# A shorter chain for the layer norms, statistics taken from the output bank, and two moves of work in the second mixer group

### What is the reference?

```python
def _ffn(hidden, Wr, br, W1, b1, W2, b2, ln_w, ln_b):
    logits = x @ Wr.T + br
    topk_vals, topk_idx = jax.lax.top_k(logits, 2)
    topk_w = jax.nn.softmax(topk_vals, axis=-1)
    for e in range(8):
        cw = jnp.sum(topk_w * (topk_idx == e), axis=-1)
        y = jax.nn.gelu(x @ W1[e].T + b1[e], approximate=False) @ W2[e].T + b2[e]
        out = out + cw[:, None] * y
    z = out + x
    z = (z - mu) * jax.lax.rsqrt(var + 1e-12) * ln_w + ln_b
    return z

def _attn(x, ...):
    x1 = x @ w1_w.T + w1_b
    x_conv = _silu(_depthwise_conv(x1, conv_w))
    x_ssm = _ssm(x_conv, A, B_ssm, C_ssm, D_ssm)
    v = _silu(x @ v1_w.T + v1_b)
    return x_ssm * v @ w2_w.T + w2_b

x = x + 0.5 * _ffn(_layernorm(x), ...)
x = x + _attn(_layernorm(x), ...)
x = x + 0.5 * _ffn(_layernorm(x), ...)
```

### What does the change do?

The chain that turns the statistics into scale and offset gets fewer instructions: it works on the variance times 128 and takes the reciprocal root from one integer instruction and one polynomial in two factors. The statistics of x2 (run 2) are taken by VectorE from the PSUM bank of the output product instead of from `resid`, and ScalarE's copy of the bank to `resid` waits for them. ScalarE applies all four quads of ("a", 1). The rank product of run 2 comes one gate product earlier on TensorE, and the third opening product of group 0's output comes after two turns.

```diff
-                first = units(g, ("aT", (0, 1)), ("v", (0,)), ("aT", (2,)), ("v", (1,))) + [("ranks", 2)]
-                first += units(g, ("aT", (3,)), ("conv", (1,)), ("v", (2, 3)))
+                first = units(g, ("aT", (0, 1)), ("v", (0,))) + [("ranks", 2)]
+                first += units(g, ("aT", (2,)), ("v", (1,)), ("aT", (3,)), ("conv", (1,)), ("v", (2, 3)))
...
             def copy_mixed(g, k):
                 key = ("o", g, k)
                 wait_unit(act, key)
+                act.wait_ge(mixed_measured, k + 1)
...
             wait_unit(act, ("o", 0, 3))
+            apply_norm(("a", 1), 0)
             apply_norm(("a", 1), 1)
...
-                for k in (0, 1, 2):
-                    if g == 0:
-                        start_project(g, k)
+                if g == 0:
+                    start_project(g, 0)
+                    start_project(g, 1)
                 turn_gated(g, 0)
                 turn_gated(g, 1)
+                if g == 0:
+                    start_project(g, 2)
                 project(g, 0)
...
             gate_product(1, 0)
+            ranks(2)
             turn_normed("aT", 1, ("a", 1), 2)
             gate_product(1, 1)
-            ranks(2)
...
+            def measure_mixed(k):
+
+                key = ("o", 0, k)
+                wait_unit(dve, key)
+                for i in range(4):
+                    ins = nc.vector.bn_stats(st[:, 0, 4 * k + i, :], bank(key)[:, i * D:(i + 1) * D])
+                ins.then_inc(mixed_measured, 1)
+                dve.wait_ge(mixed_measured, k + 1)
...
-                settle(nc.vector.scalar_tensor_tensor(t, t, 0.25, t, ALU.mult, ALU.mult))
-
-                settle(nc.vector.scalar_tensor_tensor(spread, spread, 1.0 / D, t, ALU.mult, ALU.add))
-
-                settle(nc.vector.tensor_scalar(t.bitcast(I32), spread.bitcast(I32), 1, None, ALU.arith_shift_right))
-                nc.vector.tensor_scalar(spread, spread, -0.5, None, ALU.mult)
-                settle(nc.vector.tensor_scalar(scale.bitcast(I32), t.bitcast(I32), -1.0, float(0x5F3759DF),
+                settle(nc.vector.scalar_tensor_tensor(t, t, D / 4, t, ALU.mult, ALU.mult))
+
+                settle(nc.vector.tensor_tensor(spread, spread, t, ALU.add))
+
+                settle(nc.vector.tensor_scalar(scale.bitcast(I32), spread.bitcast(I32), -0.5, float(0x5F37642F),
                                                ALU.mult, ALU.add))
                 settle(nc.vector.tensor_tensor(t, scale, scale, ALU.mult))
+                nc.vector.tensor_scalar(scale, scale, RSQRT_LEAD * D ** 0.5, None, ALU.mult)
                 settle(nc.vector.tensor_tensor(t, t, spread, ALU.mult))
-                nc.vector.tensor_scalar(spread, spread, 2.25, None, ALU.mult)
-                settle(nc.vector.scalar_tensor_tensor(t, t, 5.0 / 3.0, t, ALU.add, ALU.mult))
-                settle(nc.vector.scalar_tensor_tensor(scale, t, 1.25, scale, ALU.add, ALU.mult))
-                settle(nc.vector.tensor_tensor(t, scale, scale, ALU.mult))
-                nc.vector.tensor_scalar(scale, scale, 1.5, None, ALU.mult)
-                settle(nc.vector.tensor_tensor(t, t, spread, ALU.mult))
-                settle(nc.vector.scalar_tensor_tensor(scale, t, 1.5, scale, ALU.add, ALU.mult))
+                (first_1, first_0), (second_1, second_0) = RSQRT_FACTORS
+                nc.vector.scalar_tensor_tensor(spread, t, first_1, t, ALU.add, ALU.mult)
+                settle(nc.vector.scalar_tensor_tensor(t, t, second_1, t, ALU.add, ALU.mult))
+                settle(nc.vector.scalar_tensor_tensor(scale, spread, first_0, scale, ALU.add, ALU.mult))
+                settle(nc.vector.scalar_tensor_tensor(scale, t, second_0, scale, ALU.add, ALU.mult))
                 return nc.vector.scalar_tensor_tensor(offset, middle, -1.0, scale, ALU.mult, ALU.mult)
...
-            measure(("x", 2), 0, 1, 2, 3)
+            for k in range(QUADS):
+                measure_mixed(k)
...
             find_two_norms(("x", 2), ("a", 1), LN_EPS_BLOCK)
-            apply_norm(("a", 1), 0)
             choose(2)
```

### What did one profiled run look like?

The page is one execution under the profiler, slowest core; times in us unless marked ns, Lnnn a source line. Parts: engine busy times, 40 slices in busy tenths (PEclk is TensorE's granted clock), DMA queues, the critical chain, the costliest instruction groups (busy, mean ns, idle before and its releaser), DMA issues.

```text
span 479.0 us, 13103 instructions
## 1 busy us (share of the span) xinstructions
PE 356.6 (74%) x4711; PEld 338.0 (71%) x4711; DVE 382.4 (80%) x1083; ACT 290.1 (61%) x395; POOL 288.6 (60%) x295
## 2 busy tenths in 40 slices
PE   8891079999999970499979998979999999910000
PEld 8361068999999970398868988979999999910000
DVE  4898948999988988984878755869876689876876
ACT  4755809888788853262175852678888888805120
POOL 6077778771077765786040477757770477757771
PEclk9565579999999996599987999799999999975555
DMA  7954934755465741111000011156564575622321
GB/s 285 393 160 77 361 96 116 143 154 118 102 132 141 146 110 50 51 41 55 1 1 1 19 56 49 56 106 134 148 151 111 118 150 140 124 74 92 114 77 55
DMA packets 85888, 53.97 MB, mean 113 GB/s; under 512 B 56514, under 2 KB 77250, under 8 KB 85314
## 3 DMA queue, kind: packets, MB, share of 16 engines
q1 hardware_dynamic: 77636, 36.35, 28.3%
q0 software_dynamic: 8192, 16.79, 14.1%
HBM read 16.38 MB, written 26.25 MB: 89 GB/s over the span
## 4 chain that ended last, share of the span: by engine, by line
PE 36%; DVE 26%; POOL 12%; issue 11%; DMA 8%; ACT 4%; DVEq 2%; SPq 0%; POOLq 0%; ACTq 0%
POOL slot_x L543 7%; POOL stage L559 5%; PE y_ps L955 4%; PE z_ps L938 4%; PE z_ps L940 4%; PE z_ps L939 4%; PE y_ps L956 4%; PE y_ps L957 4%; DVE tile_y L1414 3%; DMA slot_y<-tile_y 3%; DVE st L1186 3%; DVE xn L1512 3%; DVE W L1395 2%; DMA stage<-slot_y,slots 2%; PE z_ps L892 1%
## 5 line engine op out<-in xcount | busy, mean ns | idle before, releaser
L559 POOL DMA_INDIRECT stage<-slot_y,slots x128 | 139.7, 1092 | 85.1 <-issue 83.9
L543 POOL DMA_INDIRECT slot_x<-halves,slots x128 | 135.8, 1061 | 77.6 <-DVE halves L1257 39.7
L703 ACT ACTIVATE hid<-z_ps,scales 128x1024 f32<-128x1024 f32 x80 | 87.2, 1090 | 37.6 <-PE z_ps L940 33.1
L1403 DVE SCALAR_TENSOR_TENSOR split_buf<-hid,scales,split_buf 128x1024 f16<-128x1024 f32 x40 | 51.3, 1282 | 22.6 <-ACT split_buf L707 21.2
L1403 DVE SCALAR_TENSOR_TENSOR turned<-hid,scales,turned 128x1024 f16<-128x1024 f32 (+1 forms) x40 | 49.1, 1228 | 12.6 <-ACT turned L707 7.8
L938 PE MATMUL z_ps<-tile_x,W 128*128 128x128 f16 x320 | 55.6, 219 | 3.3 <-DMA tile_x<-slot_x 3.3
L955 PE MATMUL y_ps<-W,split_buf 128*128 x320 | 55.7, 219 | 2.5 <-DVE split_buf L1403 2.0
L956 PE MATMUL y_ps<-W,split_buf 128*128 x320 | 55.7, 219 | 0.0
L957 PE MATMUL y_ps<-W,split_buf 128*128 x320 | 55.7, 219 | 0.0
L939 PE MATMUL z_ps<-tile_x,W 128*128 128x128 f16 x320 | 55.6, 219 | 0.0
L940 PE MATMUL z_ps<-tile_x,W 128*128 128x128 f16 x320 | 55.6, 219 | 0.0
(11 more groups left out here) (277 smaller groups left out, 1079.2 us busy)
## 6 DMA issues: line engine op xcount, KB each, us to landing
slot_y<-tile_y SPq DMA_DIRECT2D x76, 128.0 KB
slot_x<-tile_y SPq DMA_DIRECT2D x2, 2560.0 KB, 9.3
resid<-in_x SPq DMA_DIRECT2D x8, 256.0 KB, 9.9
stage<-in_W1T SPq DMA_DIRECT2D x1, 2048.0 KB, 14.2
stage<-in_W2T SPq DMA_DIRECT2D x1, 2048.0 KB, 18.4
slot_x<-halves,slots POOLq DMA_INDIRECT x128
stage<-slot_y,slots POOLq DMA_INDIRECT x128, 2.5
vec<-in_vectors SPq DMA_DIRECT2D x1, 1024.0 KB, 10.2
```

Of the source, the lines that this page charges most:

```text
L543: pool.indirect_dma_start(out=slot_x[g], in_=halves[:, g, j, :], in_offset=None, out_offset=bass.IndirectOffsetOnAxis(ap=slots[:, g, k, j: ...
L559: pool.indirect_dma_start(out=stage[:, g, k, j, :], out_offset=None, in_=slot_y[g], in_offset=bass.IndirectOffsetOnAxis(ap=slots[:, g, k, ...
L703: nc.scalar.activation(hid[:, half, :, rows], z_ps[half][:, :, rows], ACT.Gelu, scale=INV1).then_inc(gelu_done, 1)
L1403: nc.vector.scalar_tensor_tensor(hid_lo[tile.slot][:, :, rows], hid[:, half, :, rows], SH, hid_hi[tile.slot][:, :, rows], ALU.mult, ALU.su ...
```

### What were the times without the change?

| | |
|---|---|
| median of 3 runs | 483.7 us (481.45 to 484.05) |
| profiled execution | 481.14 us, span 479.0 us |
| granted TensorE clock, mean | 0.851 of full |
| TensorE busy | 356.6 us (74%) |
| VectorE busy | 382.4 us (80%), 1083 instructions |
| ScalarE busy | 290.1 us (61%) |
| GpSimd busy | 288.6 us (60%) |
| chain that ended last | PE 36%, DVE 26%, POOL 12%, issue 11%, DMA 8%, ACT 4% |

### Did it help?

Faster: a run takes 1.2% less time than it did.

| | before | after |
|---|---|---|
| median, first comparison | 483.0 us (481.45 to 484.05, 4 runs) | 477.14 us (475.45 to 477.98, 4 runs) |
| ratio, first comparison | | 0.9877 (95% interval 0.9836 to 0.9918) |
| median, second comparison | 482.21 us (11 runs) | 478.16 us (6 runs) |
| ratio, second comparison | | 0.9913 (0.9889 to 0.9938) |
| profiled execution | 481.14 us, span 479.0 | 477.98 us, span 475.8 |

The kernel is faster, by 4.1 us (0.9%) in the comparison with more runs. The norm chain of c of group 0 behind the first tiles, the kernel before, runs from its first start to its last in 3.30 us; the last line is the first of the joint chain of x2 and a1. Columns: start us, busy us.

A forecast was written before the change was run, and what follows sets the result against it. The profiled execution was taken as one chain, with VectorE's norm chains on it at four places. 2.8 us from these plus 2.1 us at the scatter gave 4.9 us off 483.7 us, 478.8; predicted 479.0 us, range 476.8 to 481.8.

The forecast's parts named there:

- 2.8 us for the chain at four places: Norm chain on VectorE: 19 instructions become 15, saving 0.7 us each time, four times on the path.
- 2.1 us for the moves at the scatter: Scatter of x2: of choose's 2.6 us earlier start, 2.1 us reach the scatter, as ScalarE's halves of x2 hold the split.
- the first place: First norm of x, which places the slots that release the first scatter: shorter chain saves 0.7 us.
- Four places on the path: VectorE's norm chains: first norm of x, c and a of group 0, the last part; 0.7 us each, 2.8 us together.
- x3's norm: Ahead of the second tiles: TensorE and VectorE gain 0.7 us from it, helping the tiles follow the earlier scatters.
- 0.85 us up to the joint chain: Before x2's scatter: bank statistics and earlier turns win 0.85 us up to the chain of x2 and a1.
- Choose 2.6 us earlier, the scatter 2.1 us: Behind the joint chain: choose starts 2.6 us earlier; ScalarE's halves of x2 hold the split, so 2.1 us reach the scatter.
- The scatters pass the gain on to the tiles: Second tiles: the 32 scatters pass on 2.1 us, since the first tile had waited 1.47 us for its load.
- The strongest way to the other side: Held copies of x and group 1's mixer push TensorE past the scatters' end: some 4 us lost, 485 us; slower 0.04.

### Why was the prediction right, and where a step of it missed?

**The time.** 479.0 us was forecast, from 4.9 us of gain; measured were 477.14 us (ratio 0.9877) and, with more runs, 478.16 us (ratio 0.9913, 4.1 us less than before). Both lie in the range of 476.8 to 481.8 us. That the sum came so close is in part luck: of its two terms, 2.8 us for the chain at four places and 2.1 us for the moves at the scatter, the first place brought 0.1 us instead of 0.7, and of the 2.1 us at most 0.6 (1.8 less 1.27, see below) reached the first GELU of the second tiles, while the end brought 1.0 to 1.2 us instead of 0.7.

**The main cause is the shorter norm chain.** With it alone in the kernel before, the time was 479.53 us against 482.34 us, a ratio of 0.9932 (0.9908 to 0.9956); with every part of the change except the shorter chain, 482.32 us, a ratio of 0.9998 (0.9973 to 1.0024). The instructions from the chain's first start to its last took 3.30 us before and 2.60 us after behind the first tiles, the 0.7 us that the prediction had from the rows.

In what follows "the point" is the start of the norm chain of c of group 0 behind the first tiles; times counted from it leave the first stage out.

**Four places on the path.** The prediction counted the first norm of x, c and a of group 0, and the last part, 0.7 us each. The two behind the first tiles brought 1.27 us: the joint chain of x2 and a1 starts 69.45 us after the point in the kernel before and 68.19 us with the chain alone. The last part brought more than 0.7 us: from GELU of the last tile to the end took 61.20 us before, 60.04 and 60.18 us in the two profiles after, and 60.10 us with the chain alone. The first place brought little. The work was 0.55 us earlier at the rank product (17.61 against 18.16 us), but VectorE then stood 0.57 us in the middle of placing the slots where it had not before, and the slots came at 21.58 us instead of 21.72 us; with the chain alone they came at 22.20 us, later than before, as choose had waited 0.96 us for TensorE. On the other side there is a place that the prediction kept off the path, x3's norm: once the tiles start behind TensorE and no longer behind the scatter, x3's norm, choose and the rank product are on the path. That may be one reason why the change with and without the short chain differs by 0.0085 in ratio, about 4 us, and not by 2.8 us.

**0.85 us up to the joint chain, with the statistics from the bank as a part.** The early statistics are worth nothing: with them taken behind the copies again, the joint chain started at 67.63 us from the point, and with them from the bank at 67.56 us. From the bank they end early, and VectorE then waits 1.77 us for ScalarE's norm of c; behind the copies they end so late that this wait is gone, and VectorE goes on at the same time (61.72 us from the point, against 61.66 us). What the moves brought there is 0.5 to 0.6 us, and it fits the opening product put back on TensorE: with the moves and the old chain, the turns started 0.7 us earlier (51.77 us against 52.47 us from the point).

**Choose 2.6 us earlier, the scatter 2.1 us.** This held. Choose starts 3.65 us earlier (70.43 us from the point instead of 74.08), 2.4 us of it beyond the two chains ahead, and the split of x2 then waited 0.68 us for ScalarE's halves. The scatter gained 3.25 us (81.65 us from the point instead of 84.90), 2.0 us beyond the 1.27 us.

**The scatters pass the gain on to the tiles: this step failed.** The prediction argued from the 1.47 us that the first product had waited for its load, and from x3's norm. In the trace after, that wait is gone and TensorE is the last to be ready. Of 3.25 us at the scatter, 1.0 us was left at the first GELU in one profile and 1.8 us in the other (the kernel with the chain alone had 1.6 us there). Two things stood in the way.

First, the mixer of group 1 did not come earlier by as much as the scatter. The last turn of a started 7.30 us behind ScalarE's first quad of a before and 8.66 us behind it after. With the moves and the old chain ScalarE's extra quad (1.5 us) can account for it: the last turn of a came 0.9 us later than before, and the mixer, x3's norm and its choose with it. But the extra quad is not the only thing that can hold it. With the short chain alone, and no quad more on ScalarE, the distance was 8.65 us too: TensorE's warm-up products ahead of the turns ran at half the clock and ended 2.55 us behind the start of ScalarE's first quad, against 1.62 us before. With the quad put back on VectorE in the kernel after it was 9.66 us.

Second, TensorE ended its warm-up at 304.1 us and idled 3.06 us until VectorE's rank, and behind that its granted clock was half (1.2 GHz) of its full level (2.4 GHz): the second warm-up of 16 products took 3.76 us where it took 2.02 us before, and the tiles' first products ran at half the clock too. The kernel before had a stretch at half the clock as well, but on its first warm-up, which took 5.86 us instead of 3.37 us and still ended 0.60 us ahead of the rank product. The 0.9998 of the moves alone is in line with both: they win 1.09 us at the scatter and are 0.8 us later at GELU (133.16 against 132.36 us from the point).

The Trainium skill, "TensorE: Matmul & The Clock Gate", Part 1, says that the gate passes 1.2 GHz when TensorE has idled and 2.4 GHz when it has been busy, and that the moment of the switch varies from run to run. The trace agrees in the levels: the granted clock was 1.00 in the 2 us in which the engine idled, and 0.52 and 0.50 in the 4 us behind it, and starts of tile products lay 0.10 to 0.11 us apart, then 0.05 to 0.06 us. It agrees in the variation as well: of the same program, one profile had a last warm-up of 3.76 us and the other of 2.97 us. It does not agree that busy goes with the full clock: in the kernel before the clock was 0.50 from 304 to 308 us while TensorE was busy all of that time.

**What is only argued, or open.** A warm-up lengthened to fill the idle time brought GELU to 129.76 us from the point, 0.8 to 1.6 us earlier than in the profiles of the whole change, yet the kernel took 479.86 us (0.9953), no less than the whole change; its clock fell to 0.64 and 0.51 without any idle time, only earlier. So the low clock explains the start of the tiles, and it is neither shown that the idle time lowers it nor that mending it shortens the kernel. That the moves add something on top of the chain isn't shown by the times either: 0.9932 and 0.9913 have overlapping intervals. And from the point on, the profiles of the whole change are 2.0 and 2.8 us shorter than the one of the kernel before; where the rest of the 4.1 us lies can't be told from them, as the first stage alone differs by 1.4 us between two profiles of the same program.

**The strongest way to the other side** was that the held copies and the rank product, which waits for choose, would push TensorE past the scatters' end and cost 4 us. The outcome came true in part: TensorE did become the last to be ready, and the first tiles ran at the lower clock. The two causes named did not: without the hold on the copies the last turn of a started at 79.22 us from the point, with it at 79.15 us, and the rank product of run 2 waited 0.27 us for VectorE, against 0.26 us before. Of the scatter's gain 1.2 to 2.3 us were lost on the way to the tiles, and no more.

### What carries over to other kernels?

A chain of small dependent instructions is worth its count of waits wherever it stands on the path, and this can be read off the rows: three waits of 0.21 us and one filler, here 0.7 us each. Where another engine is just as late, little of it arrives, as with the first norm of x here (0.14 us). A wait of an engine for a load is only so much slack for whatever else feeds that engine: ahead of moving work, follow the second path to the same point and compare both. Here the moves made the scatter 1.09 us earlier without the short chain, and the last turn of the mixer's input 0.9 us later. And where a stage opens with warm-up products, look at what stretch a low clock falls on: a dip like it was free in the kernel before, on products with time to spare, and cost 0.9 to 1.7 us in the kernel after, on the products that the tiles waited for.

### What did the runs show of the hardware that was not expected?

While VectorE splits the weights (from 45 to 55 us), single scatters of GpSimd took 2.02 us instead of 0.96 us, none to two of them by profile: none in the first profile after, one before, two in the second profile after. Each makes the scatters behind it 1.06 us later. The first GELU came at 69.96, 70.87 and 71.35 us in these three, in the order of their long scatters but less than 1.06 us apart for each, and in the other five profiles, with one or two long scatters, at 70.51 to 73.42 us. So they go along with a late start of the first tiles, and not all of its spread is explained. GpSimd's timeline, the kernel before:

```profile
47.37 0.96 POOL L543 DMA_INDIRECT slot_x<-halves,slots  x1 [0.30 <-issue]
48.64 2.02 POOL L543 DMA_INDIRECT slot_x<-halves,slots  x1 [0.30 <-issue]
50.96 0.96 POOL L543 DMA_INDIRECT slot_x<-halves,slots  x1 [0.30 <-issue]
```

The Trainium skill, "GPSIMD Engine Reference", section "1. Specifications", says that GpSimd shares its SBUF interfaces with VectorE and meets contention with VectorE instructions that have two SBUF inputs. The split of the weights is such an instruction (it reads stage and W, 9.79 us for eight of them from 44.96 us on in the kernel before), but eight of them ran in each profile and at most two scatters were long, so no run here shows that this is the cause.

A granted TensorE clock of half its full level stood under an unbroken row of products: 0.50 from 304 to 308 us in the kernel before, where the engine was busy for 4.00 of the 4.00 us with warm-up products, behind products of 8 columns.

Taking statistics from a PSUM bank cost VectorE 0.89 us for four of them and from SBUF 0.87 us, so the bank is no dearer as a source.
